# Plain fp32 in the second layer of all networks, and queries and keys in four buffers

## What was changed

The second layers (gelu output by down weights) become one plain fp32 product in place of three fp32r ones, both for the shared networks and for the routed ones. The gelu outputs are no longer split, and the down weights are no longer split or stored twice: a block's weights shrink from 1024 KB to 768 KB, and the down weights go from the input to their places by DMA alone. Queries and keys get four buffers in place of two, and the order of the products on the shared banks changes: q and k of heads 2 and 3 (index 1) move from slots 31 and 32 to slots 2 and 4 of the next pass, and the v products move to other slots, one of them to 31.

```diff
-WW = 4 * FF
+WW = 3 * FF
-SHARED = {2: [("v", (0, 0, 1), "h")], 3: [("mean2", 0, "f")], 4: [("v", (0, 1, 1), "h")], 5: [("var2", 0, "f")],
-          6: [("v", (1, 0, 1), "h")], 7: [("spread2", 0, "f")], 8: [("v", (1, 1, 1), "h")], 9: [("logits", 0, "f")],
+SHARED = {2: [("q", 1, "h")], 3: [("mean2", 0, "f")], 4: [("k", 1, "h")], 5: [("var2", 0, "f")],
+          6: [("v", (0, 0, 1), "h")], 7: [("spread2", 0, "f")], 8: [("v", (0, 1, 1), "h")], 9: [("logits", 0, "f")],
           10: [("q", 2, "h")], 11: [("xrow", 0, "f")], 12: [("k", 2, "h")], 13: [("mean", 0, "n")],
-          15: [("prefix", 0, "f"), ("q", 3, "h")], 16: [("k", 3, "h")], 17: [("var", 0, "n")], 19: [("spread", 0, "n")],
-          21: [("v", (0, 0, 0), "n")], 22: [("v", (0, 1, 0), "n")], 24: [("q", 0, "n")],
-          25: [("v", (1, 0, 0), "n")], 26: [("k", 0, "n")], 28: [("v", (1, 1, 0), "n")],
-          31: [("q", 1, "n")], 32: [("k", 1, "n")], 33: [("base", 0, "f")]}
+          15: [("prefix", 0, "f"), ("v", (1, 0, 1), "h")], 16: [("q", 3, "h")], 17: [("var", 0, "n"), ("v", (1, 1, 1), "h")],
+          18: [("k", 3, "h")], 19: [("spread", 0, "n")],
+          22: [("v", (0, 0, 0), "n")], 24: [("v", (0, 1, 0), "n")], 26: [("q", 0, "n")],
+          28: [("k", 0, "n")], 29: [("v", (1, 0, 0), "n")], 31: [("v", (1, 1, 0), "n")], 33: [("base", 0, "f")]}
...
-            k_full = [sb(f"k_full{r}", [P, NT]) for r in range(2)]
-            q_only = [[sb(f"q_only{j}{r}", [P, NT]) for r in range(2)] for j in range(2)]
+            k_full = [sb(f"k_full{r}", [P, NT]) for r in range(4)]
+            q_only = [[sb(f"q_only{j}{r}", [P, NT]) for r in range(4)] for j in range(2)]
...
                 if loads_weights(body):
+                    for e in range(NSH):
+                        sp.dma_start(ew_dn[:, e * FF:(e + 1) * FF], ew[e][:, FF:2 * FF]).then_inc(dn_loaded, 16)
+                    for r in range(NEXP + 1):
+                        sp.dma_start(wblk[r][:, 2 * FF:WW], ew[NSH + r % NEXP][:, FF:2 * FF]).then_inc(dn_copied, 16)
...
-                pe.wait_ge(g_lo_done, body.at(d + 1, f=SBLOCKS))
-                last = three(dn[:, 0:NT], ew_hi[:, cols], ew_lo[:, cols], g_hi[d % 2][:], g_lo[d % 2][:],
-                             start=d == 0, stop=d == SBLOCKS - 1)
+                pe.wait_ge(gelu_done, body.at(d + 1, f=SBLOCKS))
+                last = nc.tensor.matmul(dn[:, 0:NT], ew_dn[:, d * P:(d + 1) * P], g_raw[d % 2][:],
+                                        start=d == 0, stop=d == SBLOCKS - 1)
...
-                        wait(act, g_lo_done, body.at(d - 1, f=SBLOCKS))
                         act.wait_ge(up_done, body.at(d + 1, f=SBLOCKS))
                         nc.scalar.activation(g_raw[d % 2][:], up[:, 0:NT], ACT.Gelu,
                                              bias=up_bias[:, d:d + 1]).then_inc(gelu_done, 1)
...
-                    if body.f and d is not None:
-                        act.wait_ge(gelu_done, body.at(d + 1, f=SBLOCKS))
-                        nc.scalar.activation(g_hi[d % 2][:], g_raw[d % 2][:], ACT.Copy).then_inc(g_hi_done, 1)
...
-                    d = up_at(s)
-                    if body.f and d is not None:
-                        pool.wait_ge(g_hi_done, body.at(d + 1, f=SBLOCKS))
-                        nc.gpsimd.tensor_tensor(g_lo[d % 2][:], g_raw[d % 2][:], g_hi[d % 2][:].bitcast(F32),
-                                                ALU.subtract).then_inc(g_lo_done, 1)
...
-                        pe.wait_ge(lo_made, b.at(FB, fb + 1))
-                        three(dn_banks[b.ring()][:], weights(b, "dn_hi", fb), weights(b, "dn_lo", fb),
-                              gb_hi[fb][:], gb_lo[fb][:], start=fb == 0, stop=fb == FB - 1).then_inc(dn_made, 1)
+                        pe.wait_ge(gelu_made, b.at(FB, fb + 1))
+                        nc.tensor.matmul(dn_banks[b.ring()][:], weights(b, "dn", fb).bitcast(F32), gact[fb][:],
+                                         start=fb == 0, stop=fb == FB - 1).then_inc(dn_made, 1)
...
-                        wait(act, lo_made, b.at(FB, fb - 1))
-                        nc.scalar.activation(gb_raw[fb % 2][:], up_banks[fb % 2][:], ACT.Gelu,
+                        wait(act, dn_made, b.at(FB, fb + 1 - FB))
+                        nc.scalar.activation(gact[fb][:], up_banks[fb % 2][:], ACT.Gelu,
```

More of the change, by code:

```diff
@@ L468, in sb @@
                 return sbuf(name, shape, dt, second)
-            ew_hi, ew_lo = sb("ew_hi", [P, NSH * WCH], F32R), sb("ew_lo", [P, NSH * WCH], F32R)
-            wst = [sb(f"wst{i}", [P, WCH]) for i in range(2)]
-            wpack = [sb(f"wpack{i}", [P, WW], F32R) for i in range(2)]
+            ew_hi, ew_lo = sb("ew_hi", [P, NSH * FF], F32R), sb("ew_lo", [P, NSH * FF], F32R)
+            ew_dn = sb("ew_dn", [P, NSH * FF])
+            wst = [sb(f"wst{i}", [P, FF]) for i in range(2)]
+            wpack = [sb(f"wpack{i}", [P, 2 * FF], F32R) for i in range(2)]
             x1_hi, x1_lo = sb("x1_hi", [P, NT], F32R), sb("x1_lo", [P, NT], F32R)
@@ L481, in build @@
             g_raw = [sb(f"g_raw{r}", [P, NT]) for r in range(2)]
-            g_hi = [sb(f"g_hi{r}", [P, NT], F32R) for r in range(2)]
-            g_lo = [sb(f"g_lo{r}", [P, NT], F32R) for r in range(2)]
             h_next, h_res, h2, acc = (sb(n, [P, NT]) for n in ("h_next", "h_res", "h2", "acc"))
@@ L517, in build @@
             ext_stored = sem("ext_stored")
+            dn_loaded, dn_copied = sem("dn_loaded"), sem("dn_copied")
             next_loaded = sem("next_loaded")
@@ L538, in build @@
             gelu_done = sem("gelu_done")
-            g_hi_done = sem("g_hi_done")
-            g_lo_done = sem("g_lo_done")
             dn_done = sem("dn_done")
@@ L616, in packed @@
             def packed(e, lo):
-                return wpack[e % 2][:].rearrange("p (m k c) -> p m k c", m=2, k=2)[:, :, lo, :]
+                return wpack[e % 2][:, lo * FF:(lo + 1) * FF]
             def up_at(s):
@@ L651, in sp_body @@
                             wait(sp, w_lo_done, e - 1)
-                            sp.dma_start(wst[e % 2][:], ew[e]).then_inc(w_loaded[e % 2], 16)
+                            sp.dma_start(wst[e % 2][:], ew[e][:, 0:FF]).then_inc(w_loaded[e % 2], 16)
                         r = e - 1 - NSH
@@ L655, in sp_body @@
                             sp.wait_ge(w_lo_done, e)
-                            sp.dma_start(wblk[r], wpack[r % 2][:].bitcast(F32)).then_inc(w_stored[r % 2], 16)
+                            sp.dma_start(wblk[r][:, 0:2 * FF], wpack[r % 2][:].bitcast(F32)).then_inc(w_stored[r % 2], 16)
                             if r == 0:
-                                sp.dma_start(wblk[NEXP], wpack[0][:].bitcast(F32)).then_inc(w_stored[0], 16)
+                                sp.dma_start(wblk[NEXP][:, 0:2 * FF], wpack[0][:].bitcast(F32)).then_inc(w_stored[0], 16)
                 if body.f:
@@ L742, in pe_scores @@
                 p, b, j = head_of(u)
-                r = p % 2
                 wait(pe, relu_done, count(u - 1, UNITS))
-                if p >= 2:
+                if p >= 1:
                     kq, kk = use_of(body, "q", p), use_of(body, "k", p)
@@ L753, in pe_scores @@
                     q0 = b * TP + c * IC
-                    last = nc.tensor.matmul(z[u % 2][0:NI[c], c * TP:(c + 1) * TP], q_only[j][r][:, q0:q0 + NI[c]],
-                                            k_full[r][:, b * TP:(b + 1) * TP], start=True, stop=True)
+                    last = nc.tensor.matmul(z[u % 2][0:NI[c], c * TP:(c + 1) * TP], q_only[j][p][:, q0:q0 + NI[c]],
+                                            k_full[p][:, b * TP:(b + 1) * TP], start=True, stop=True)
                 last.then_inc(z_done, 1)
             def pe_up(pe, body, d):
-                e, fb = divmod(d, FB)
-                cols = slice(e * WCH + fb * P, e * WCH + (fb + 1) * P)
+                cols = slice(d * P, (d + 1) * P)
                 if d == 0:
@@ L769, in pe_dn @@
             def pe_dn(pe, body, d):
-                e, fb = divmod(d, FB)
-                cols = slice(e * WCH + 512 + fb * P, e * WCH + 512 + (fb + 1) * P)
                 if d == 0:
                     wait(pe, comb_done, body.at(0, f=1))
-                pe.wait_ge(g_lo_done, body.at(d + 1, f=SBLOCKS))
-                last = three(dn[:, 0:NT], ew_hi[:, cols], ew_lo[:, cols], g_hi[d % 2][:], g_lo[d % 2][:],
-                             start=d == 0, stop=d == SBLOCKS - 1)
+                    if body.i is None and body.nf == 0:
+                        pe.wait_ge(dn_loaded, 16 * NSH)
+                pe.wait_ge(gelu_done, body.at(d + 1, f=SBLOCKS))
+                last = nc.tensor.matmul(dn[:, 0:NT], ew_dn[:, d * P:(d + 1) * P], g_raw[d % 2][:],
+                                        start=d == 0, stop=d == SBLOCKS - 1)
                 if d == SBLOCKS - 1:
@@ L827, in act_shared @@
                     if what == "k":
-                        nc.scalar.activation(k_full[arg % 2][:], sh[:, 0:NT], ACT.Copy).then_inc(free, 1)
```

(26 more changed lines are left out.)

## The computation

```python
h = tok(x, W0, b0, pos0, W1, b1, pos1, W2, b2, pos2, scale_emb)   # three patch sizes, 221 tokens, d = 128
h = h + attn(layernorm(h), W_qkv, W_out, b_out)                   # 8 heads of 64, sparsemax
h = h + ffn(layernorm(h), ...)

# ffn, over tokens t
hs = gelu(einsum('td,nfd->ntf', t, sw1) + sb1)                    # 2 shared networks, f = 512
shared = einsum('ntf,ndf->td', hs, sw2) + sb2.sum(axis=0)
probs = softmax(t @ gate_w.T + gate_b)
top_v, top_i = top_k(probs, 2)
hr = gelu(einsum('td,efd->etf', t, rw1) + rb1)                    # 8 routed networks
oe = einsum('etf,edf->etd', hr, rw2) + rb2
routed = einsum('etd,te->td', oe, cw)                             # cw: top_v at top_i
```

## Where the time went without the edit

| | before |
|---|---|
| time, median of 3 (lowest to highest) | 3348.56 us (3345.31 to 3359.97) |
| profiled execution: time, span | 3344.51 us, 3342.7 us |
| TensorE busy, VectorE, ScalarE, GpSimd | 85%, 70%, 55%, 36% |
| mean granted TensorE clock | 0.958 |
| granted clock, 1440 to 1514 us (one group) | 0.98 |
| granted clock, 1514 to 1522 us (just after a border of groups) | 0.60 |
| granted clock, 1522 to 1586.5 us | 1.00 |
| granted clock, 1586.5 to 1594 us (the next border) | 1.00 |
| stretch 2760 to 3340 us (routed stage): TensorE, VectorE, ScalarE, GpSimd busy | 479, 385, 358, 451 of 580 us |
| the same stretch: granted clock, DMA share, rate | 0.94, 0.86, 201 GB/s |

### One profiled run, no edit

How to read it: one execution, slowest core, us unless ns; L and a number is a source line. 1 busy time by engine, 2 the same in 40 slices (tenths; PEclk the granted TensorE clock), 3 DMA queues, 4 the chain that set the end, 5 groups by cost and what they waited for, 6 DMA issues and landing times. The chain is left out here.

```text
span 3342.7 us, 56034 instructions
## 1 busy us (share of the span) xinstructions
PE 2832.2 (85%) x15156; PEld 2408.3 (72%) x15156; DVE 2347.6 (70%) x7723; ACT 1828.7 (55%) x3526; POOL 1218.3 (36%) x1042
## 2 busy tenths in 40 slices
PE   7998788888888888888888888888888846989885
PEld 5887577777777777777777777777777735777764
DVE  3321678777877778877777787877778735776774
ACT  3110555655655566565556566555655525766663
POOL 0000322333332223333222333322233334888887
PEclk9999899999999999999999999999999968999998
DMA  5322500000000000000000000000000018998886
GB/s 167 120 99 75 182 21 16 15 15 16 18 18 23 15 15 15 16 18 17 23 15 15 15 16 17 18 23 15 15 15 16 15 39 232 215 225 199 210 212 112
DMA packets 138668, 212.53 MB, mean 64 GB/s; under 512 B 42720, under 2 KB 106720, under 8 KB 128352
## 3 DMA queue, kind: packets, MB, share of 16 engines
q1 hardware_dynamic: 71984, 175.26, 16.3%
q0 software_dynamic: 64896, 35.24, 8.0%
q10 hardware_dynamic: 1584, 0.15, 0.0%
HBM read 145.23 MB, written 64.87 MB: 63 GB/s over the span
## 5 line engine op out<-in xcount | busy, mean ns | idle before, releaser
L854 ACT ACTIVATE a<-bank,ntau 111x221 f32<-111x221 f32 (+1 forms) x1024 | 399.4, 442 | 690.3 <-DVE ntau L1022 689.5
L801 PE MATMUL bank<-at_full,v_full 111*128 111x222 f32 (+1 forms) x2048 | 512.8, 373 | 151.7 <-ACT at_full L879 151.7
L1090 POOL TENSOR_TENSOR g_lo<-g_raw,g_hi 128x444 fp32r<-128x444 f32 x256 | 288.3, 1126 | 905.5 <-ACT g_hi L875 905.3
L1006 DVE MAX8 cand<-bank 111x8 f32<-111x221 f32 (+1 forms) x1024 | 355.7, 387 | 289.8 <-PE bank L754 271.1
L801 PEld LDWEIGHTS bank<-at_full,v_full 111*128 111x128 f32 (+1 forms) x2048 | 362.5, 193 | 239.6 <-ACT at_full L879 226.1
L1527 POOL DMA_INDIRECT out_T<-yrow,ids x280 | 450.6, 1609 | 151.3 <-issue 84.0
L754 PE MATMUL bank<-k_full,q_only 128*111 128x222 f32 (+1 forms) x2048 | 488.4, 362 | 2.6 <-ACT a L854 2.6
L754 PEld LDWEIGHTS bank<-k_full,q_only 128*111 128x111 f32 (+1 forms) x2048 | 367.9, 180 | 38.9 <-issue 11.8
L1009 DVE MATCH_REPLACE8 z_rest<-cand,bank 111x221 f32<-111x221 f32 (+1 forms) x1024 | 379.7, 379 | 0.0
L1013 DVE MAX8 cand<-z_rest 111x8 f32<-111x221 f32 (+1 forms) x1024 | 349.0, 383 | 37.6
L1109 POOL DMA_INDIRECT bins<-xrow,slot_i x256 | 350.9, 1371 | 60.7 <-issue 60.7
(11 more groups left out here) (212 smaller groups left out, 5964.2 us busy)
## 6 DMA issues: line engine op xcount, KB each, us to landing
wb<-wblk SPq DMA_DIRECT2D x70, 1024.0 KB
raw<-in_xT SPq DMA_DIRECT2D x32, 792.0 KB, 5.7
xr<-bins SPq DMA_DIRECT2D x70, 288.0 KB, 3.3
wblk<-wpack SPq DMA_DIRECT2D x9, 1024.0 KB, 4.8
h_scratch<-stage SPq DMA_DIRECT2D x8, 888.0 KB, 5.0
h_next<-h_scratch SPq DMA_DIRECT2D x32, 222.0 KB, 6.0
h_res<-h_scratch SPq DMA_DIRECT2D x32, 222.0 KB, 2.7
out_T<-brow SPq DMA_DIRECT2D x32, 222.0 KB
```

Source lines behind the costliest of these rows:

```text
L801: last = nc.tensor.matmul(y[:, b * TP:(b + 1) * TP], v_full[0:n, b, jc, cols], at_full[u % 2][0:n, jc, :], start=u == 0 and jc == 0, stop= ...
L854: last = nc.scalar.activation(a[u % 2][0:NI[c], c, 0:T], z[u % 2][0:NI[c], c * TP:c * TP + T], ACT.Relu, bias=ntau[0:NI[c], u, c:c + 1])
L1006: nc.vector.max(cd[0:NI[c], c, 0:8], zu[0:NI[c], c * TP:c * TP + T])
L1090: nc.gpsimd.tensor_tensor(g_lo[d % 2][:], g_raw[d % 2][:], g_hi[d % 2][:].bitcast(F32), ALU.subtract).then_inc(g_lo_done, 1)
```

## Measured

The edit saved 2.7% of the run time.

| | before | after |
|---|---|---|
| time, median | 3348.11 us | 3258.05 us (3256.4 to 3259.8) |
| ratio, 95% interval | | 0.9725 (0.9701 to 0.9748) |
| profiled span | 3342.7 us | 3258.1 us |
| TensorE, VectorE, ScalarE, GpSimd busy | 85%, 70%, 55%, 36% | 89%, 61%, 49%, 28% |
| group loop, us a group | 72.33 | 70.35 |

What follows compares the result with a forecast made beforehand. It took no engine as full in the group loop and GpSimd's scatters as the routed stage's bound. Per group 1.1 plus 1.7 less 0.5 us gives 2.3 us, 74 us in all; with 5 us routed, 79 us: 3270 us (3205 to 3345).

Steps and rivals of the forecast that it cites:

- shorter waits for ScalarE: Group loop: without ScalarE's eight copies ahead of the evacuation TensorE waits for, 1.7 us a group saved.
- The border term: Border between groups: base transposes can start about 1.1 us sooner, a v bank being freed earlier; 1.1 us a group saved.
- which way that would go: Low clock after one border (0.60): may vanish or become more frequent; no size given, it widens the range.
- The added TensorE time: Group loop: plain fp32 second-layer products add about 1 us a group on TensorE, of which 0.5 us lands on the path.
- The routed stage: Routed stage: stays bound by GpSimd's 280 scatters of 1.61 us, added TensorE time fits in; 5 us saved.
- The slow end: Both stages: all added TensorE time on the path (31 and 37 us), ScalarE waits only slack; about 3400 us; slower 0.09.

## Review

### Why the prediction was right in its time and wrong in some of its terms

**ScalarE's copies are the main cause, and larger than forecast.** Of the 84.6 us between the two profiled spans the group loop gave 61.7 us, 1.99 us a group, and the routed stage 19.3 us. The prediction gave shorter waits for ScalarE 1.7 us of its 2.3 us a group. With eight copies of 0.57 us a group put back alone, read by nobody, the changed kernel went from 3258.05 to 3364.55 us and from 70.35 to 73.6 us a group: 3.2 us. ScalarE is busy about half the time, but it goes through its work in order, and a copy stands in front of the evacuations that TensorE waits for: at_full, xrow, the q copy. In the old order copies and GpSimd's subtractions together were worth 2.53 us a group; the copies' share there was not run alone, but in the new order the subtractions behind the copies added only 0.26 us, which is within what such runs differ by.

**The border term failed, and the new order had the wrong sign.** The prediction gave the new order 1.1 us a group, since the base transposes could start as soon as acc is ready. They did: they now start 0.15 us after acc ends, in place of 1.24 us. The step that failed was to count an earlier start of one instruction as an earlier end of the border. At the borders under full clock the next group's first MAX8 came 3.67 us after the end of acc, where it was 3.68 us before. VectorE is not back any earlier: its first record of the next pass comes 2.7 to 3.0 us after the branch that ends the old one, in both kernels. The scores that MAX8 reads now end 0.7 us ahead of it, in place of 0.1 us, and so the time won on TensorE is lost. On average of all borders MAX8 came 4.66 us after the start of acc, where it was 4.51 us, since 18 of 29 borders had a granted clock under 0.9, in place of 5; the prediction had left open which way that would go. The order as a whole costs: with the old order back alone the kernel took 3245.88 us, 12 us less than with the change as made, 0.5 us a group. Between two kernels that have the copies and the subtractions and differ by the order alone it was 3376.97 against 3327.6 us, 1.48 us a group. Where outside the border the new order loses is not shown.

**The added TensorE time hid better than forecast.** The prediction let 0.5 us of about 1 us a group land on the path. With the old order, the copies and the subtractions all back and the product left plain, the group took 72.38 us against 72.33 us: 0.05 us, less than such runs differ by. TensorE's work did grow as forecast, from 62.6 to 63.7 us a group, but its waits for at_full shrank from 4.3 to 3.2 us. In the kernel without the copies, where those waits are shorter, this price was not measured.

**The routed stage was mis-sized.** The prediction held that GpSimd's scatters bound it, which they do, gave it 5 us, and took the scatter as 1.61 us. It became 19.3 us shorter, because the scatter itself became 66 ns shorter when VectorE's splitting went. With that splitting put back alone, on a constant tile, the scatters were 1609 ns again, exactly as before, and the kernel 3278.98 us, 21 us slower.

The sum fitted (3270 us forecast, 3258.05 us measured) by luck, because the errors offset each other: a border worth 1.1 us whose order cost 0.5 us, a product charged 0.5 us that was nearly free, copies and subtractions worth 2.53 us in place of 1.7 us, and 14 us more from the routed stage. The slow end that the prediction put at about 3400 us adds up to 3417 us by its own terms, 31 and 37 us on top of the time before. Three small parts were not tested: the four buffers alone, which every run kept, the 6.7 us before the first acc, where half as many weights are split, and the 3.1 us lost between the loop and the first scatter.

### What to carry to other kernels

An engine at half load is not slack when it works in order and others wait for its evacuations: count what stands in its queue in front of them, by the wait that ends each stall. An instruction moved earlier is worth only what the next stage gains; measure the step to that stage, on every engine that it waits for, and run an order apart from the arithmetic it came with, as here the better kernel has the new arithmetic and the old order. A bound by GpSimd's scatters can be eased on VectorE, by taking away work with two inputs in SBUF that overlaps them.

### What the runs showed of the hardware

VectorE and GpSimd held each other up, and the one that started later waited. In the loop the scan took 0.22 us alone and up to 1.16 us over a subtraction on GpSimd of 1.13 us. Ahead of the loop one took 2.26 us, over a subtraction of the weights of 2.36 us. All 121 long scans of the loop before the change had started after the subtraction that they met. In the routed stage it was GpSimd that waited, as the timeline of the kernel before shows:

```profile
2992.72 0.69 DVE L1488 TENSOR_TENSOR gb_lo<-gb_raw,gb_hi 128x512 fp32r<-128x512 f32 x1
2993.03 1.80 POOL L1527 DMA_INDIRECT out_T<-yrow,ids  x1 [0.30 <-issue]
```

The scatter starts while the subtraction runs until 2993.41 us, and takes 1.80 us in place of 1.55 us. Of the 280 scatters of that stage 54 of 107 that overlapped a subtraction but no cast took over 1.58 us, 63 of 141 with a cast, and none of 32 with neither. Among the 107 it was the start that decided: 53 of the 58 that began after the subtraction were long, and one of the 49 that began first. The Trainium skill, page "SBUF — State Buffer", section "Who interferes with whom", says that a VectorE instruction with two SBUF inputs contends with a GpSimd instruction that reads SBUF, and that the order of issue decides which of two is held up. The trace agrees, by the counts just given: the scan and both subtractions read two tiles in SBUF, and the scatter reads its row numbers there.

The same contention was worth 21 us in the routed stage and, with subtractions of 0.93 us, 0.07 to 0.26 us a group in the loop. In the routed stage it fell on the engine that set the pace, in the loop on one that had waits to absorb it.

VectorE's return to its loop is a second wait that the list of releasers does not show. From its branch at the end of a pass to its first record of the next one, VectorE took 2.7 to 3.0 us at the borders under full clock, before the change and after it.
